# A fused attention and expert kernel: second products issued in twos behind every other first product

## What was changed

The second product becomes a helper, and is issued for two slots together at the end of every odd slot. Its waits, its operands and the number of matmuls are as before, and so is what VectorE, ScalarE and GpSimd are given, and in which order.

```diff
+                def second(slot):
+                    c2, event = second_product(slot, base, off)
+                    if c2.exists():
+                        pair, chunk = event // CHUNKS, event % CHUNKS
+                        at = slice(chunk * CHUNK, (chunk + 1) * CHUNK)
+                        if not c.exists():
+                            wait(pe, h_ready, SLOTS * c2.m + 2 * pair + 2)
+                        wait(pe, y_weighted, SLOTS * c2.m + event - 1)
+                        for half in range(2):
+                            last = mm(ps_y[half * CH:(half + 1) * CH, event % 2, :], w2_sb[:, pair + EPAIRS * half, :],
+                                      h[:, 2 * pair + half, at])
+                        last.then_inc(mm2_done, 1)
+
                 for slot in range(SLOTS):
...
-                    c2, event = second_product(slot, base, off)
-                    if c2.exists():
...
-                        last.then_inc(mm2_done, 1)
+                    if slot % 2 == 1:
+                        second(slot - 1)
+                        second(slot)
```

## The program it belongs to

```python
def step(acc, params):
    w1, bb1, w2, bb2, we = params
    h = jax.nn.gelu(xf @ w1 + bb1, approximate=False)   # 64 -> 128, the first product
    y = h @ w2 + bb2                                    # 128 -> 64, the second product
    return (acc + we[:, None] * y, None)
...
x = x + _L0_conv_ref(_ln_c(x), ...)      # row attention: q, k of 8 channels, softmax, v
t = t + _L0_ffn_ref(_ln_t(t), ...)       # gate, softmax, top 2, experts
```

## Baseline

| what | value |
|---|---|
| median time of 3 runs | 440.75 us (440.49 to 441.64) |
| span of the profiled execution | 441.2 us |
| busy: PE / DVE / ACT / POOL | 403.4 / 362.3 / 275.9 / 260.6 us |
| chain that ended last, by engine | PE 47%, DVE 30%, issue 14% |
| one image, from a slot 3 transpose (232.79) to the next (257.62) | 24.8 us |
| PE idle ahead of the zb transposes of L696, until DVE's x_split is there | 12.7 us in all |
| DVE idle ahead of the weighting (L672), until PE's ps_y is there | 21.1 + 16.5 us in all |

### Profiler output for the unedited kernel

How to read it: one execution, slowest core, us unless ns; L and a number is a source line. 1 busy time by engine, 2 the same in 40 slices (tenths; PEclk the granted TensorE clock), 3 DMA queues, 4 the chain that set the end, 5 groups by cost and what they waited for, 6 DMA issues and landing times.

```text
span 441.2 us, 9537 instructions
## 1 busy us (share of the span) xinstructions
PE 403.4 (91%) x3072; PEld 231.6 (52%) x3072; DVE 362.3 (82%) x806; ACT 275.9 (63%) x352; POOL 260.6 (59%) x231
## 2 busy tenths in 40 slices
PE   5778789998999989898999989898999999999994
PEld 5656654555555454555555454555555464545441
DVE  2296949999898989999898989999898979685544
ACT  1333487766684867666684867666685867574750
POOL 7555554665757475665757475665857454553435
PEclk9988999999999999999999999999999999999998
DMA  5980070526236181806235181706335181718262
GB/s 119 176 167 0 3 181 14 134 63 159 61 70 151 33 186 24 183 10 154 63 94 123 30 187 24 185 8 146 71 87 130 29 190 28 190 27 192 58 159 49
DMA packets 40103, 43.65 MB, mean 99 GB/s; under 512 B 26768, under 2 KB 31888, under 8 KB 40080
## 3 DMA queue, kind: packets, MB, share of 16 engines
q1 hardware_dynamic: 38896, 43.06, 44.0%
q10 hardware_dynamic: 1184, 0.30, 0.3%
HBM read 38.62 MB, written 4.72 MB: 98 GB/s over the span
## 4 chain that ended last, share of the span: by engine, by line
PE 47%; DVE 30%; issue 14%; POOL 3%; ACT 2%; DVEq 1%; DMA 1%; POOLq 0%; ACTq 0%
PE ps_h L768 16%; PE ps_y L682 16%; DVE gy L672 5%; DVE x_split L612 5%; PE zb L682 4%; DVE probs_t L592 3%; PE za L682 2%; DVE x_split L609 2%; PE zb L696 2%; DVE s_sum L443 2%; DVE xn L596 2%; PE za L696 1%; DVE top_ranks L510 1%; PE za L703 1%; POOL rstd L309 1%
## 5 line engine op out<-in xcount | busy, mean ns | idle before, releaser
L381 ACT ACTIVATE h<-ps_h,b_col 128x1024 f32<-128x1024 f32 x128 | 142.5, 1115 | 90.5 <-PE ps_h L768 89.8
L345 POOL TENSOR_TENSOR acc<-acc,gy 128x512 f32<-128x512 f32 x96 | 124.9, 1303 | 123.4 <-DVE gy L672 123.0
L682 PE MATMUL ps_y<-h,w_sb 128*64 128x512 f32 x512 | 137.0, 614 | 0.4 <-DVE gy L672 0.3
L768 PE MATMUL ps_h<-x2t,w_hi 128*128 128x512 f32 x256 | 92.9, 444 | 0.0
L672 DVE SCALAR_TENSOR_TENSOR gy<-ps_y,b_col,cw_all 128x512 f32<-128x512 f32 x96 | 71.5, 744 | 19.9 <-PE ps_y L682 16.5
L768 PE MATMUL ps_h<-x2t,w_lo 128*128 128x512 f32 x256 | 80.8, 397 | 0.0
L768 PEld LDWEIGHTS ps_h<-x2t,w_hi 128*128 128x128 f32 x256 | 39.4, 194 | 44.6 <-issue 31.0
L309 POOL TENSOR_TENSOR rstd<-var,minus_half 128x8 f32<-128x8 f32 x32 | 52.6, 1643 | 10.7 <-DVE var L458 10.5
L768 PEld LDWEIGHTS ps_h<-x2t,w_lo 128*128 128x128 f32 x256 | 48.4, 189 | 11.4
L302 POOL TENSOR_TENSOR xc<-resid,mean 128x512 f32<-128x512 f32 x32 | 33.8, 1057 | 22.7 <-DVE mean L448 19.0
L682 PEld LDWEIGHTS ps_y<-h,w_sb 128*64 128x64 f32 x512 | 26.2, 135 | 29.8 <-issue 23.9
(11 more groups left out here) (87 smaller groups left out, 593.2 us busy)
## 6 DMA issues: line engine op xcount, KB each, us to landing
cw_all<-cw_rows SPq DMA_DIRECT2D x128, 256.0 KB, 5.5
out<-resid SPq DMA_DIRECT2D x15, 256.0 KB, 2.6
resid<-in_x SPq DMA_DIRECT2D x1, 512.0 KB, 4.9
h<-in_L_ffn_W SPq DMA_DIRECT2D x2, 256.0 KB, 5.8
cw_rows<-cw_t SPq DMA_DIRECT2D x16, 32.0 KB, 1.9
resid<-in_x SPq DMA_DIRECT2D x1, 256.0 KB, 4.2
resid<-in_x ACTq DMA_DIRECT2D x1, 256.0 KB, 4.7
w_sb<-in_L_ffn_W SPq DMA_DIRECT2D x1, 256.0 KB, 5.8
```

What stands on the lines that cost most here:

```text
L345: pool.tensor_tensor(acc[c.par][:, at], acc[c.par][:, at], gy[:, event % 2, :], ALU.add)\
L381: nc.scalar.activation(h[:, slot, :], ps_h[:, slot % 2, :], ACT.Gelu, bias=b1_col[:, e:e + 1])\
L682: return nc.tensor.matmul(*args, start=True, stop=True)
L768: last = nc.tensor.matmul(ps_h[:, slot % 2, at], part[:, e, :], x2t[c.par][:, at], start=part is w1_hi, stop=part is w1_lo)
```

## A guess before measuring

The prediction took the kernel as bound by TensorE and VectorE, each in fixed order and handing work to each other. A net 5.3 us an image gave 69 + 6, so 440.75 + 75 = 516 us, between 488 and 538.

## Measured

Slower: a run takes 23.1% more time than it did.

The kernel became slower by 23%: 543.0 us (541.1 to 544.95) against 440.6 us, a ratio of 1.231 (95% interval 1.227 to 1.236). The profiled executions span 539.4 and 441.2 us, 98.2 us apart.

What follows compares the result with a forecast made beforehand.

Steps and rivals of the forecast that it cites:

- the main mechanism: Even slots' second products move behind odd slots' first products; VectorE, in fixed order, wants them in the old place and pays new waits in full.
- Four late products: VectorE's weightings in slots 2, 0, 4 and 6 start late by 2.5, 1.4, 1.6 and 1.3 us, 6.8 us an image.
- Net 5.3 us an image: On VectorE, the 6.8 us of late products less some 1.5 us absorbed leaves about 5.3 us an image.
- 1.5 us of old waits that the shifts absorb: VectorE already waited some 1.5 us an image for products, such as 0.72 us ahead of slot 4's weighting; this offsets lateness.
- Thirteen images in full and the last three at 2 us each: Thirteen images pay the net loss in full, the last three, with less beside them, about 2 us each: 69 + 6 us.
- The case for faster: Back-to-back first products feed ScalarE earlier, fewer TensorE switches close issue gaps: 0.4 us an image, about 434 us; chance 0.02.

## Review

### Why the prediction was wrong

The prediction said 516 us (488 to 538); measured were 543.0. The direction and the main mechanism held; the time lies outside the range. The step that failed is the clock of TensorE, which the prediction put at nothing without a reason: it took 16.3 us in the ten images of the steady part. With the clock kept up by idle matmuls the kernel took 530.1 us, inside the range. That the rest comes so near the forecast is in part luck, as errors of other terms offset each other.

**Main cause of the outcome.** VectorE runs in fixed order and had almost no slack (about 23.6 us of instructions and gaps in an image of 24.8). Its weightings (line 672) take the second products out of `ps_y`. The change delivers the products of slots 0, 2, 4 and 6 later, while VectorE keeps its place for them, so x_split (the split of the normalized tokens, line 612), the routing and the softmax behind those weightings all move. VectorE's idle time ahead of the weightings rose from 37.6 to 134.0 us. With the products issued in the same twos, but the odd slot's one slot earlier instead of the even slot's one slot later, the kernel took 441.7 us, against 441.2 before. So nearly the whole loss of 102 us comes from the lateness, with the fall of the clock that it brings, and no loss from grouping shows. The Trainium skill (Perfetto Trace Analysis, section Tensor Engine Instruction (MATMUL, LD_WEIGHTS)) says that VectorE, ScalarE and GpSimd keep strict first-in, first-out order; the trace agrees, as no VectorE instruction passed the waiting weighting in 4.21 us.

**Four late products, 2.5 us in slot 2, 1.4 in slot 0, 1.6 in slot 4 and 1.3 in slot 6, together 6.8: right in kind, two of the four mis-sized.** With TensorE kept busy in its waits, so that its clock stayed full but for one image in ten, VectorE waited 2.6, 1.5, 0.9 and 1.8 us, together 6.8. Slots 2 and 0 held. Slot 6 cost 0.5 more and slot 4 0.7 less: VectorE already comes to slot 4 late from slot 2, and TensorE has caught up. With the products of slots 2 and 3 put back in their old order it waited 2.5 there.

**Net 5.3 us an image, after 1.5 us of old waits that the shifts absorb: too small.** In the run with the idle matmuls an image took 31.11 us against 24.86, 6.25 more. The old waits were 1.25, so the waits grew by 5.6, close to 5.3 because the errors of slots 4 and 6 offset; the other 0.7 is in stretches of VectorE that became longer, which the sum had no term for and whose cause stays open.

**The missing term: TensorE's clock.** The prediction costed every matmul at its duration before and never asked what the longer waits do to the clock. The granted clock of the kernel before is 1.00 through its steady part, that of the kernel after 0.92, with stretches at 0.60 behind waits of TensorE, such as 2.73 us for x_split and 2.52 us for the shifted scores. The Trainium skill (TensorE: Matmul & The Clock Gate, section What's actually happening) describes two levels, 1.2 GHz when the engine has been idle and 2.4 when busy. The trace agrees in the two levels (the same pair of first-product matmuls takes 1.05 or 0.63 us), though not every wait brought the lower one: behind one of 2.97 us the clock stayed full. Filling the waits with idle matmuls took 1.63 us off a steady image and brought 543.0 to 530.1 us; that is 12.9 and not 16.3, as this run lost some 5 us outside the steady part. VectorE already waits for the products behind such a wait, so the slow matmuls lie on the path: in slot 2 the wait is 4.2 instead of 2.6.

**Thirteen images in full and the last three at 2 us each: both miscounted.** Only ten images run in the steady part, the start of the run lost 1.0 us, and the last three images cost 16.7 us together, 5.6 each. The prediction took those as cheap, with less work beside them. Their products still come late, and they cost almost as much as a steady image at the full clock.

So against the predicted 75 us the profiled executions are 98.2 us apart: ten steady images 78.8 (of them 62.5 at the full clock, 16.3 from the clock), the last three 16.7, the two ends 2.7. Without the clock's 16.3 it would be about 82. The ten images at 6.25 instead of thirteen at 5.3 (69) take some 6 us off the forecast, and the last three images and the ends put 13 on.

**The case for faster** (fewer switches on TensorE, an earlier ScalarE) did not appear: with pairs and no lateness the kernel was even with the one before, to 0.4%.

### What to carry to other kernels

When work is regrouped on one of several engines that run in fixed order, list for each product where its consumer stands: here delivering early was free (441.7 us) and delivering every second product one slot late cost 23%. Then look at the waits that the delay makes on the matmul engine itself: if they are long, price the matmuls behind them at the lower clock too, and expect it to vary from image to image. Prices of single moves do not carry over: undoing one late pair made the wait at the next rise from 0.9 to 2.5 us.

### What the runs showed of the hardware that was not expected

TensorE's clock did not follow the length of its wait alone. In one execution of the changed kernel a wait of 2.73 us ahead of the x_split transposes was followed by matmuls at half speed (1.05 us) and one of 2.97 us an image later by matmuls at full speed (0.63 us). With only slots 2 and 3 issued as a pair, the clock fell in two of ten images (behind waits of 2.24 and 2.08 us), and held in the others behind waits of 1.54 to 2.25. With the other three pairs it fell behind a wait of 2.04 us for the gate weights, the matmuls behind it taking 1.01 us. Which waits are hit was not explored further.
